# A graph network on one core: two-tensor picks, three chunk banks and one turned bank, whole message sums, ScalarE prologue copies, f16 turning

### Which function is being tuned?

```python
edge_index = jnp.stack([src, dst])
h = jnp.maximum(_layernorm(x, axis=-1), 0.0)
x = x + L0(h, edge_index, W, gamma, beta, mean, var)
h = jnp.maximum(_layernorm(x, axis=-1), 0.0)
x = x + L1(h, edge_weight, manifold_weights, src, dst)

# L0: one message per edge, summed at its row (= src) node
row, col = edge_index
e = concatenate((h[row], h[col] - h[row]), axis=1)
m = einsum('ec,oc->eo', e, W) * inv + (beta - mean * inv)   # inv = gamma*rsqrt(var+eps)
L0 = segment_sum(m * sigmoid(m), row, N)

# L1: ten layers with the weighted adjacency
H = h;  Z = mw[0] * H
for l in 1..10:
    H = segment_sum(edge_weight[:, None] * H[src], dst, N)
    Hn = norm(H, axis=1, keepdims=True)
    H = H / (Hn + 1e-8) * tanh(Hn + 1e-8)
    Z = Z + mw[l] * H
```

### What was edited?

Nine instead of eight of a group's 16 picks are made by VectorE, with `scalar_tensor_tensor`. The over-tiles' batch of a block comes one place later. Chunks rotate through three PSUM banks instead of two; turned source picks have one bank instead of two, which ScalarE empties before it takes the nonlinearity. The high and low halves of the messages are summed in one matmul of 128 columns, and the two results are added to `z_acc` one after the other. In the prologue the copies out of PSUM and two scalings are ScalarE's, the bias enters by a row of ones, and the last rows of x are loaded ahead of the edges. In the layers a product is split in f16 high (ScalarE) and low (VectorE) halves and turned by f16 matmuls.

```diff
-        if over and over[-1][0] < g0 + BT:
+        if over and (g0 + BT >= NG or over[-1][0] < g0):
             out.append(over)
             over = []
+        out.append([(g, g, True) for g in range(g0, min(NG, g0 + BT))])
...
+CHUNK_BANK = (1, 5, 6)
+LAST_AT = 2 * C
...
-BY_DVE = 8
+BY_DVE = 9
...
+            sp.wait_ge(pads_ready, 2)
+            sp.dma_start(z_acc[0:TOP, NJ - 1, :], x_d[N - TOP:N, :]).then_inc(x_loaded, 16)
             for dram, tile in ((src_d, src_row_i), (dst_d, dst_row_i), (ew_d, w_row)):
...
         def _(act):
+            for c in range(NC):
+                d0, nb = c * CHUNK, BLOCKS[c]
+                act.wait_ge(h0_turned, c + 1)
+                nc.scalar.activation(h0t[0:C, d0:d0 + nb * P], ps[4 + c % 2][0:C, 0:nb * P], ACT.Copy).then_inc(h0t_copied, 1)
+            for c in range(NC):
+                j0, nb = c * BPC, BLOCKS[c]
+                act.wait_ge(pq_made, c + 1)
+                nc.scalar.activation(pq[:, j0:j0 + nb, :], ps[6 + c % 2][:, 0:nb * 2 * C].rearrange("p (j c) -> p j c", c=2 * C),
+                                     ACT.Copy).then_inc(pq_copied, 1)
+            act.wait_ge(pq_copied, NC)
+            nc.scalar.activation(q16[:, :, 0:C], pq[:, :, C:2 * C], ACT.Copy, scale=UP).then_inc(pq_high, 1)
+            nc.scalar.activation(p_block[:, :, 0:C], pq[:, :, 0:C], ACT.Copy, scale=UP).then_inc(pq_high, 1)
...
+                    act.wait_ge(turned_ready, n + 1)
+                    if n >= DEEP:
+                        act.wait_ge(batch_added, n - DEEP + 1)
+                    nc.scalar.activation(edge_src[n % DEEP][:, 0:nt, :], ps[0][:, 0:nt * P].rearrange("p (t b) -> p t b", b=P),
+                                         ACT.Copy).then_inc(src_out, 1)
                     act.wait_ge(pre_ready, n + 1)
...
                     nc.scalar.activation(msg[n % DEEP][:, 0:nt * C], ps[4][:, 0:nt * C], ACT.Silu, scale=1.0 / UP).then_inc(msg_done, 1)
...
+            def high_half(k, c, b):
+
+                nd = CHUNKS[c][1]
+                act.wait_ge(product_ready, k + 1)
+                nc.scalar.activation(turn_hi[b][:, 0:nd], ps[ACC[c]][:, 0:nd], ACT.Copy, scale=A_HI).then_inc(turn_hi_ready, 1)
...
+                if c == NC - 2:
+                    high_half(k + 1, NC - 1, 1 - b)
...
-                    last = nc.vector.tensor_scalar(is_rank[g % 2][:, t, :], iota16, rank_x[g % 2][:, t:t + 1], None, ALU.is_equal)
+                    last = nc.vector.scalar_tensor_tensor(out=is_rank[g % 2][:, t, :], in0=iota_h, scalar=rank_x[g % 2][:, t:t + 1],
+                                                          in1=ones, op0=ALU.is_equal, op1=ALU.mult)
...
                         nc.vector.scalar_tensor_tensor(out=z_acc[:, a, :], in0=ps[7][:, 0:C], scalar=keep, in1=z_acc[:, a, :],
                                                        op0=ALU.mult, op1=ALU.add).then_inc(sums_out, 1)
+                        dve.wait_ge(sums_out, 2 * a + 1)
+                        nc.vector.scalar_tensor_tensor(out=z_acc[:, a, :], in0=ps[7][:, C:2 * C], scalar=keep, in1=z_acc[:, a, :],
+                                                       op0=ALU.mult, op1=ALU.add).then_inc(sums_out, 1)
...
+            def low_half(k, c, b):
+
+
+                nd = CHUNKS[c][1]
+                dve.wait_ge(turn_hi_ready, k + 1)
+                nc.vector.scalar_tensor_tensor(out=turn_lo[b][:, 0:nd], in0=turn_hi[b][:, 0:nd], scalar=-1.0 / A_HI,
+                                               in1=ps[ACC[c]][:, 0:nd], op0=ALU.mult, op1=ALU.add).then_inc(bank_free, 1)
...
+                if c == NC - 2:
+                    low_half(k + 1, NC - 1, 1 - b)
...
                 pe.wait_ge(picks_ready, n + 1)
+                if n >= 1:
+                    pe.wait_ge(src_out, n)
                 if n >= 2:
-                    pe.wait_ge(src_out, n - 1)
                     pe.wait_ge(dst_ready, n - 1)
...
-                    nc.tensor.matmul(ps[n % 2][:, u * P:(u + 1) * P], by_src[u], ident_h, start=True, stop=True)
+                    nc.tensor.matmul(ps[0][:, u * P:(u + 1) * P], by_src[u], ident_h, start=True, stop=True)
...
-                    for h in range(2):
-                        last = nc.tensor.matmul(ps[7][:, 0:C], edges, msg16[n % DEEP][:, u, h * C:(h + 1) * C],
-                                                start=False, stop=False)
+                    last = nc.tensor.matmul(ps[7][:, 0:2 * C], edges, msg16[n % DEEP][:, u, :], start=False, stop=False)
...
-                            before = (a, c - 2) if c >= 2 else (a - 1, c + 4)
+                            before = (a, c - 3) if c >= 3 else (a - 1, c + 3)
...
-                            nc.tensor.matmul(ps[5 + c % 2][:, :], zeros_h[:, 0:P], zeros_h, start=True, stop=False)
+                            nc.tensor.matmul(ps[CHUNK_BANK[c % 3]][:, :], zeros_h[:, 0:P], zeros_h, start=True, stop=False)
...
-                    last = nc.tensor.matmul(ps[TURN[c]][0:r, u * C:(u + 1) * C], halves_sb[b][:, u * P:u * P + r],
-                                            fold[:], start=True, stop=True)
+                    nc.tensor.matmul(ps[TURN[c]][0:r, u * C:(u + 1) * C], turn_hi[b][:, u * P:u * P + r], fold_h[:, 0, :],
+                                     start=True, stop=False)
+                    last = nc.tensor.matmul(ps[TURN[c]][0:r, u * C:(u + 1) * C], turn_lo[b][:, u * P:u * P + r], fold_h[:, 1, :],
+                                            start=False, stop=True)
```

More of the change, by code:

```diff
@@ L62, in block_batches @@
     for g0 in range(0, NG, BT):
-        out.append([(g, g, True) for g in range(g0, min(NG, g0 + BT))])
-        if over and over[-1][0] < g0 + BT:
+        if over and (g0 + BT >= NG or over[-1][0] < g0):
             out.append(over)
             over = []
+        out.append([(g, g, True) for g in range(g0, min(NG, g0 + BT))])
     return out
@@ L287, in gnn_kernel @@
         line16 = [carve([ROW // NJ], F16) for _ in range(2)]
-        halves_sb = [sb(f"halves_sb{k}", [P, CHUNK], F32) for k in range(2)]
+        fold_h = sb("fold_h", [P, 2, C], F16)
+        turn_hi = [sb(f"turn_hi{k}", [P, CHUNK], F16) for k in range(2)]
+        turn_lo = [sb(f"turn_lo{k}", [P, CHUNK], F16) for k in range(2)]
         stat = [sb(f"stat{k}", [P, NJ], F32) for k in range(4)]
@@ L304, in gnn_kernel @@
         h0_ready, h0_turned, h0t_copied = sem("h0_ready"), sem("h0_turned"), sem("h0t_copied")
-        w_turned, w_folded, pq_made, pq_copied, pq_ready, pq_stored, windows_loaded = (
-            sem(n) for n in ("w_turned", "w_folded", "pq_made", "pq_copied", "pq_ready", "pq_stored", "windows_loaded"))
+        w_turned, w_folded, pq_made, pq_copied, pq_high, pq_ready, pq_stored, windows_loaded = (
+            sem(n) for n in ("w_turned", "w_folded", "pq_made", "pq_copied", "pq_high", "pq_ready", "pq_stored",
+                             "windows_loaded"))
         dve_step, act_step = sem("dve_step"), sem("act_step")
@@ L330, in gnn_kernel @@
                              "new_ready", "hi_ready", "hh_ready"))
-        out_stored = sem("out_stored")
+        out_stored, turn_hi_ready = sem("out_stored"), sem("turn_hi_ready")
         block = ctx.enter_context(nc.Block())
@@ L351, in _ @@
             sp.dma_start(z_acc[:, 0:NJ - 1, :], x_d[0:N - TOP, :].rearrange("(j p) c -> p j c", p=P)).then_inc(x_loaded, 16)
+            sp.wait_ge(pads_ready, 2)
+            sp.dma_start(z_acc[0:TOP, NJ - 1, :], x_d[N - TOP:N, :]).then_inc(x_loaded, 16)
             for dram, tile in ((src_d, src_row_i), (dst_d, dst_row_i), (ew_d, w_row)):
                 sp.dma_start(tile[0:TQ], dram[0:FULL].rearrange("(a q p) -> q a p", q=TQ, p=P)).then_inc(edges_loaded, 16)
-            sp.wait_ge(pads_ready, 2)
-            sp.dma_start(z_acc[0:TOP, NJ - 1, :], x_d[N - TOP:N, :]).then_inc(x_loaded, 16)
             for n, dram in enumerate((src_d, dst_d, ew_d)):
@@ L632, in chunk_high @@
                 at = c * 2 * CHUNK
-                bank = ps[5 + c % 2][:, 0:nd] if c < NC - 1 else ps[7][:, C:C + nd]
+                bank = ps[CHUNK_BANK[c % 3]][:, 0:nd] if c < NC - 1 else ps[7][:, LAST_AT:LAST_AT + nd]
                 if a >= 2:
@@ L648, in _ @@
                     nc.scalar.activation(msg[n % DEEP][:, 0:nt * C], ps[4][:, 0:nt * C], ACT.Silu, scale=1.0 / UP).then_inc(msg_done, 1)
[L649 to L652, removed]
                 for a, c in DONE_AT.get(n - 3, ()):
@@ L670, in new_values @@
                 r = ROWS[c]
-                act.wait_ge(product_ready, k + 1)
-                nc.scalar.activation(halves_sb[b][:, 0:nd], ps[ACC[c]][:, 0:nd], ACT.Copy,
-                                     scale=UNSCALE).then_inc(bank_free, 1)
+                if c < NC - 1:
+                    high_half(k, c, b)
                 act.wait_ge(turned, k + 1)
@@ L748, in _ @@
             link(nc.vector.tensor_tensor(fold[:], fold[:], fold_b, ALU.add))
+            nc.vector.tensor_scalar(fold_h[:, 0, :], fold[:], UNSCALE / A_HI, None, ALU.mult)
```

(36 more changed lines are left out.)

### What did one profiled run look like?

One profiled execution on the slowest core, in us unless ns is written; L12 is line 12 of the kernel. 1 busy time (PEld: TensorE's weight loads), 2 busy tenths in 40 slices (PEclk: granted clock), 3 DMA queues, 4 the chain that ended last, 5 costly groups with the idle time before them and its releaser, 6 DMA issues.

```text
span 1800.7 us, 52182 instructions
## 1 busy us (share of the span) xinstructions
PE 1523.3 (85%) x20920; PEld 1085.4 (60%) x20920; DVE 1078.4 (60%) x3166; ACT 676.6 (38%) x1798; POOL 489.2 (27%) x913
## 2 busy tenths in 40 slices
PE   1376666588889889888998677999999999999996
PEld 1365555588888888888888633454554545545553
DVE  5799999566676676667766732443434434434334
ACT  0088888355555555555555400111111111111111
POOL 0055555255555555555555400000000000000000
PEclk9999999699999999999999989999999999999998
DMA  2300000454554554654644299988888888898884
GB/s 49 68 18 6 5 5 6 161 226 154 201 201 157 222 195 155 233 186 164 231 170 177 88 419 423 362 317 341 326 332 318 328 337 315 325 338 318 334 320 166
DMA packets 84884, 391.58 MB, mean 217 GB/s; under 512 B 31023, under 2 KB 34352, under 8 KB 53680
## 3 DMA queue, kind: packets, MB, share of 16 engines
q1 hardware_dynamic: 84656, 388.50, 57.4%
HBM read 344.53 MB, written 43.95 MB: 216 GB/s over the span
## 4 chain that ended last, share of the span: by engine, by line
PE 62%; DVE 16%; issue 9%; ACT 8%; DMA 4%; SPq 1%; ACTq 0%; POOL 0%; DVEq 0%; POOLq 0%
PE bank L1187 35%; PE bank L1136 4%; DVE arena L841 4%; DVE arena L900 4%; ACT arena L651 4%; ACT arena L636 3%; PE bank L1157 3%; DMA arena<-adjacency 3%; PE bank L1095 3%; PE bank L1134 3%; PE bank L1125 3%; PE bank L1096 2%; PE bank L1105 2%; PE bank L1140 2%; PE bank L1102 2%
## 5 line engine op out<-in xcount | busy, mean ns | idle before, releaser
L1187 PE MATMUL bank<-arena,hh_all 128*128 128x512 f16 (+1 forms) x3500 | 682.3, 353 | 33.1 <-ACTq L661 19.9
L1187 PEld LDWEIGHTS bank<-arena,hh_all 128*128 128x128 f16 x3500 | 308.2, 99 | 384.2 <-ACTq L661 20.2
L1136 PE MATMUL bank<-arena 128*128 128x96 f16 (+13 forms) x3190 | 266.8, 200 | 0.0
L982 DVE TENSOR_REDUCE n_sq<-square 128x4 f32<-128x256 f32 (+1 forms) x70 | 27.3, 390 | 393.1 <-ACT square L677 392.3
L648 ACT ACTIVATE arena<-bank 128x256 f32<-128x256 f32 (+1 forms) x350 | 132.1, 378 | 327.1 <-PE bank L1105 327.1
L936 DVE TENSOR_TENSOR arena<-bank,arena 128x384 f32<-128x384 f32 (+1 forms) x350 | 188.9, 540 | 96.8 <-PE bank L1096 96.2
L1125 PE MATMUL bank<-arena 128*128 128x64 f16 x2708 | 244.1, 192 | 0.4 <-POOL arena L577 0.3
L577 POOL TENSOR_TENSOR arena<-arena 128x256 f16<-128x256 f32 (+1 forms) x350 | 221.6, 633 | 27.9
L575 POOL CAST arena<-arena 128x256 f16<-128x256 f32 (+1 forms) x350 | 137.7, 393 | 317.6 <-ACT arena L648 312.3
L914 DVE TENSOR_SCALAR arena<-arena 128x1024 f16<-128x1024 f16 (+1 forms) x350 | 212.5, 607 | 10.9 <-DMA arena<-slot_rows 10.9
L1136 PEld LDWEIGHTS bank<-arena 128*128 128x128 f16 x3190 | 202.8, 97 | 18.0 <-issue 0.3
(11 more groups left out here) (174 smaller groups left out, 2451.1 us busy)
## 6 DMA issues: line engine op xcount, KB each, us to landing
arena<-adjacency SPq DMA_DIRECT2D x192, 1280.0 KB, 7.2
arena<-slot_rows SPq DMA_DIRECT2D x38, 1728.0 KB, 9.8
adjacency<-arena SPq DMA_DIRECT2D x25, 1536.0 KB, 5.9
arena<-slot_rows SPq DMA_DIRECT2D x10, 1760.0 KB, 11.8
arena<-slot_rows SPq DMA_DIRECT2D x2, 1696.0 KB, 9.2
slot_rows<-arena SPq DMA_DIRECT2D x79, 0.5 KB
arena<-q_halves SPq DMA_DIRECT2D x50, 24.0 KB, 1.8
p_rows<-hh_all SPq DMA_DIRECT2D x1, 800.0 KB, 5.3
```

The costliest lines, as they stand in the source:

```text
L1136: last = nc.tensor.matmul(bank, edges, edge_dst[n % DEEP][:, u, w0:w0 + wide, 1 - h], start=False, stop=False)
L1187: last = nc.tensor.matmul(ps[ACC[c]][:, 0:nd], hh[r0 % 2][part][:, j, :], a[:, part, :], start=(j == 0 and part == 0), stop=(j == NJ - 1 a ...
```

### How long did it take before?

| | |
|---|---|
| median of 3 runs | 1801.78 us (1799.32 to 1805.05) |
| the profiled execution | 1802.28 us, span 1800.7 us |
| PE busy | 1523.3 us, 85% |
| DVE busy | 1078.4 us, 60% |
| ACT busy | 676.6 us, 38% |
| POOL busy | 489.2 us, 27% |
| 100 to 385 us, mostly dealing | PE 191.6, DVE 256.4, ACT 216.0, POOL 147.8 us busy |
| 400 to 1000 us, batches | PE 538.2, DVE 409.5, ACT 326.4, POOL 314.8 us busy |
| 1100 to 1800 us, layers | PE 679.3, DVE 289.1, ACT 99.0 us busy, DMA share 0.85 |

### What did the forecast say?

It took dealing as bound by VectorE and the batches as 90% PE-busy; prologue 16, dealing 40, layers 25 and batches 38 sum to 119 us, 1801.8 to about 1683 us, range 1645 to 1728.

### What happened to the run time?

The edit saved 4.0% of the run time.

The changed kernel takes 1728.41 us (median of 4 runs, 1727.51 to 1733.17), against 1802.12 for the kernel before on the same chip: ratio 0.9596, 95% interval 0.9573 to 0.9619. It is faster by 73.7 us. The prediction was 1683 us with a range of 1645 to 1728, so the direction held and the size did not: 119 us were forecast.

The account below looks back on a forecast made before the run.

Parts of the forecast that it names:

- Dealing: Stage of 50 groups after the prologue: a group falls from 4.49 to 3.7 us, saving 40 us.
- the wrong step: In dealing: two-tensor picks should not stall behind GpSimd; at 0.2 us each, nine need 1.8 us instead of 2.9.
- The strongest way to the other side: PE waits for ScalarE in 350 batches (122 us), picks also stall, only prologue and turns gain: about 1835 us; slower 0.03.
- turns: In the layers: eight f32 matmuls at 1.00 us become f16 ones at 0.3; 60 turns give about 38 us.
- the banks' gain: In the batches: three chunk banks remove nearly all of PE's 49.4 us wait for VectorE's chunk eviction.
- Batches: Stage of 350 batches, to about 1060 us, PE busy at 90%: net gain 38 us.
- a second addition at 25 block ends: In the batches: the second message sum adds about 0.25 us to each of 25 block ends.
- ScalarE's tighter place: In the batches: one turned-row bank gives ScalarE about 1.2 us for a 0.59 us eviction, which mostly fits.
- Prologue: Stage to about 87 us: ScalarE's copies and scalings and earlier tables save about 12, earlier x rows perhaps 5; counted 16.
- Layers: Last stage, ten layers: cheaper turns give about 38 us, less new waits, net gain 25 us.
- counter-terms: In the layers: low half's extra DVE step, about 0.7 us new wait a layer, and more waiting for DMA, busy at 85%.

### Why the prediction missed

The main cause of the measured 73.7 us is in the batches: TensorE had waited 49.4 us for VectorE's eviction of one of two chunk banks, and that wait is gone. The third chunk bank, with one bank for turned rows and ScalarE's new order, made the old kernel 53.7 us faster without the rest of the change (1747.39 against 1801.12 us), and the whole batches stage won 68.5 us. The prologue added 28.1 and the layers 23.3. Dealing lost 50.8 us where 40 were to be won, and that is why the sum came out at 74 and not at 119: the other stages together won more than their forecast, 120 us against 79.

**Dealing: the wrong step.** The prediction said that VectorE's picks in "the two-tensor form should not stall" behind GpSimd's 1.53 us multiply, would take "0.2 us each", and that nine of them, with ScalarE then "as full as DVE", would bring a group from 4.49 to 3.7 us and save 40. None of these held. The new pick stalls just as the old one: its longest duration is 1683 ns against a median of 339. And each takes about 0.26 us of VectorE's time where the old one took 0.16, while there are nine in place of eight. A group went from 4.49 to 5.50 us. With the old picks, eight of them, put back the kernel took 1681.47 us, two less than the 1683 forecast, though by other terms: that it is so near is luck. What decides the stall was shown by moving one input: with the ones that the pick multiplies by in PSUM, the longest pick was 348 ns, a group 4.06 us, and the kernel took 1659.39 us. So the new pick stalls because both its tensor inputs lie in SBUF while GpSimd's multiply runs; the GpSimd side was not varied. Of the 1.8 us by which a group came out above 3.7, the stall is 1.44 and the slower picks the other 0.36. ScalarE was not the limit even then: in that run it was busy for 176 us of dealing's 214, VectorE for 211.

The Trainium skill states this rule in "SBUF — State Buffer", section "Who interferes with whom": a VectorE instruction with two SBUF inputs contends with a GpSimd instruction that reads SBUF, and one with at most one SBUF input, outside the two-port modes, does not. These runs agree, with 1683 ns for two SBUF inputs and 348 for one. The same section names tensor_scalar among the operations that can take the shared ports; the old pick, with its 1576 ns, agrees too. By these two rules the old form and the new one stall for different reasons, and exchanging them could not remove the stall; that the old pick's stall comes from a two-port mode no run here shows.

The warning was in the trace before the change. It held no two-SBUF-input operation running through a long GpSimd multiply, but it held the reverse: a small GpSimd multiply took 0.51 us in the 49 groups in which it started beside a VectorE operation with both tensor inputs in SBUF, and 0.25 us in the two in which it did not, once beside an operation with one input in PSUM. The prediction took "not the old form" to mean "not stalled", and gave no row for its 0.2 us.

**The strongest way to the other side** (about 1835 us) was half right. It held that the two-tensor picks might stall as well, which they do, and that TensorE would wait for ScalarE in each batch, which it does not: with the single turned bank in the old kernel no such wait appears between 400 and 900 us, and in the changed kernel it is 1.4 us in all. Its 1835 us does not follow from its words either: 1801.8 and 122, less 41 for prologue and turns, is 1883, and 1835 also needs the banks' gain.

**Batches: the named wait went, size too small.** Forecast 38 us, measured 68.5. The sum was 49.4 us for the chunk eviction, less about 6 for a second addition at 25 block ends and some 5, the rest of the way to 38, for ScalarE's tighter place. With three chunk banks, one turned bank and ScalarE's new order alone, that stage won 51.7 us: the 49.4 us wait went, and so did one of 16.3 us for the message sums' addition, which the sum left out, while other idle time of TensorE grew by 23 us. ScalarE's tighter place cost almost nothing, 1.4 us of waits. The second addition was sized about right as a wait, 7.7 us where none is listed with one addition, but it took the place of other idle time: TensorE was not busy for 24.5 us of the stage with two additions and 24.6 with one. The single matmul of 128 columns was given nothing: with two matmuls of 64 columns and one addition put back, the stage took 10.5 us more. About 6 us of the 68.5 stay open. Whether the bank or ScalarE's order removed the waits stays open too.

**Prologue: right way, too small.** Forecast 16 us, measured 28.1. The x rows loaded first bring the first layernorm operation from 18.82 to 6.91 us, 11.9 us where "perhaps 5" was said. The remaining 16.2 us, against 12, belong to the copies and scalings given to ScalarE, the bias by a row of ones and the tables built while TensorE works; these were not tried one by one. (The terms named, 12 and 5, make 17 and not 16.)

**Layers: right in size.** Forecast 25 us, measured 23.3. A turn's place in TensorE's stream shrank from 0.84 us (1403.19 to the next product matmul at 1404.03) to 0.23 (1384.26 to 1384.49), 37 us over 60 full turns; 38 was forecast, though 1.00 less 0.3 us over 60 turns makes 42. TensorE's waits for the turn's operands rose from 4.4 to 11.0 us and those for the streamed adjacency from 13.1 to 17.9, which leaves 25. Both counter-terms were named, and they are of the expected size.

### What carries over to other kernels?

Before one VectorE form is exchanged for another to escape a stall behind GpSimd, count its SBUF tensor inputs, look in the trace for GpSimd operations that are longer beside such an operation, and time a single instance in each form: here moving one constant operand to a free PSUM bank was worth 69 us, while the change of form, with a ninth pick, had cost 47. A wait of TensorE for a PSUM eviction, listed by the trace with its total, gave the size of what another bank and a new order of evictions won, 49.4 us listed and 53.7 us won, but not exactly: a second wait of 16.3 us went too, and 23 us of other idle time came. When an average share of a stage hides a fixed stall, look at the least, the median and the greatest duration of a line.

### What did the runs show that was not expected?

- A `scalar_tensor_tensor` of 128x128 with a per-partition scalar takes 339 ns (median) and about 0.26 us of spacing, against 243 ns and 0.16 us for `tensor_scalar` with the same output and scalar. One input in PSUM changes neither (340 ns, five picks in 1.37 us against 1.39).
- TensorE's granted clock in dealing was 0.98 at 4.49 us a group, 0.86 at 5.50 us, and 0.98 again with the old picks. At 5.50 us TensorE stood idle for 2.52 us before the work of one group and 1.23 us before that of the next; the first ran at a granted clock of 0.50 (1.2 GHz: 16 matmuls of 128 columns in 1.89 us), the second at 1.00 (2.4 GHz: 1.09 us). Both groups took 5.50 us, as VectorE was busy for 283 of 286 us.
- Two matmuls of 64 columns over the same stationary tile cost only about 8 ns more than one of 128 columns (an estimate: 10.5 us over 1354, with TensorE's idle time the same, 24.5 and 24.6 us).
- The contention works both ways: beside a VectorE operation of 128x400 with both tensor inputs in SBUF, a GpSimd multiply of 128x32 took 0.51 us in place of 0.25, in the kernel before and in the changed one (49 of 51 each).
